# Weight forms of a Winograd-style convolution: one sum moved to TensorE, the others and all low parts to VectorE

## The edit

The form t0+2 t1+4 t2 is summed on TensorE: three plain float32 matmuls of the raw taps with 1, 2 and 4 times the identity, into one of the three PSUM banks that sample 0 leaves free; ScalarE and VectorE read it there. GpSimd builds the three scaled identities and has no weight work left; t0+t2 and the low parts of t0 and t2 go to VectorE. The high and low parts of t0 and t2 are one instruction each instead of two, and so are those of the sum and the difference. The scales -1/2, -1/6 and 1/6 leave the weights and go into the output sums, whose tensor_tensor operations become scalar_tensor_tensor.

```diff
--- before.py
+++ after.py
@@ -290,14 +290,15 @@
 
         w_bufs = [at.cut(f"w_raw{i}", [128, TAPS, 2 * D]) for i, at in enumerate((*raw_at, h_raw))]
         w_raw = [w_bufs[i] for i in RAW_OF]
-        w_sum = y_raw.cut("w_sum", [128, 3, 2 * D])
+        w_sum = y_raw.cut("w_sum", [128, 2, 2 * D])
         w_ends = g_raw.cut("w_ends", [128, 2 * D])
-        w_minus, w_plus, w_two = w_sum[:, 0], w_sum[:, 1], w_sum[:, 2]
+        w_plus, w_minus = w_sum[:, 0], w_sum[:, 1]
+        eyes = y_raw.cut("eyes", [128, TAPS, 128])
 
         consts_in, norm_in, ones_set = sem("c_consts_in"), sem("norm_in"), sem("c_ones_set")
         w_in = [sem(f"w_in{i}") for i in range(3)]
-        w_ends_ready, w_signs, w_twos, w_hi, w_lo, w_lo_ends = (
-            sem(x) for x in ("w_ends_ready", "w_signs", "w_twos", "w_hi", "w_lo", "w_lo_ends"))
+        w_ends_ready, w_signs, w_twos, w_hi, w_lo, eyes_set = (
+            sem(x) for x in ("w_ends_ready", "w_signs", "w_twos", "w_hi", "w_lo", "eyes_set"))
         zeros_set, x_in = sem("zeros_set"), [sem(f"x_in{i}") for i in range(2)]
         diff_ready, stream_ready, mix_ready, s_hi, s_lo = (
             sem(x) for x in ("diff_ready", "stream_ready", "mix_ready", "s_hi", "s_lo"))
@@ -314,6 +315,14 @@
         SUMS = 8
         FREED = 1, 3, 4, 7, 8
 
+        def ends(tile):
+
+            return tile[:, 0::TAPS - 1]
+
+        def two_bank(w):
+
+            return bank[NF + w % (8 - NF)]
+
         def conv_bank(s, i):
 
             return bank[(NF * s + i) % 8]
@@ -327,7 +336,6 @@
                 prior = [v for v in range(w) if RAW_OF[v] == i]
                 if prior:
                     sp.wait_ge(w_lo, 3 * (prior[-1] + 1))
-                    sp.wait_ge(w_lo_ends, 2 * (prior[-1] + 1))
                 for k, name in enumerate(("W1T", "W2T")):
                     sp.dma_start(w_raw[w][:, :, k * D:(k + 1) * D], a[name][:, w]).then_inc(w_in[i], 16)
 
@@ -386,14 +394,11 @@
                 act.wait_ge(w_in[RAW_OF[w]], 32 * (RAW_OF[:w].count(RAW_OF[w]) + 1))
                 if w == NW - 1:
                     act.wait_ge(w_lo, 3 * w)
-                    act.wait_ge(w_lo_ends, 2 * w)
-                for f, src in ((0, raw[:, 0]), (4, raw[:, 2])):
-                    act.activation(conv_w[0][:, w, f], src, ACT.Copy).then_inc(w_hi, 1)
+                act.activation(conv_w[0][:, w, 0::NF - 1], ends(raw), ACT.Copy).then_inc(w_hi, 1)
                 act.wait_ge(w_signs, 2 * w + 2)
-                act.activation(conv_w[0][:, w, 1], w_plus, ACT.Copy, scale=G_SCALE[1]).then_inc(w_hi, 1)
-                act.activation(conv_w[0][:, w, 2], w_minus, ACT.Copy, scale=G_SCALE[2]).then_inc(w_hi, 1)
-                act.wait_ge(w_twos, 2 * w + 2)
-                act.activation(conv_w[0][:, w, 3], w_two, ACT.Copy, scale=G_SCALE[3]).then_inc(w_hi, 1)
+                act.activation(conv_w[0][:, w, 1:3], w_sum, ACT.Copy).then_inc(w_hi, 1)
+                act.wait_ge(w_twos, w + 1)
+                act.activation(conv_w[0][:, w, 3], two_bank(w)[:], ACT.Copy).then_inc(w_hi, 1)
                 if w in FIRST:
                     high(FIRST.index(w))
             act.wait_ge(consts_in, 3 * 16)
@@ -416,7 +421,12 @@
         def _(pool):
             pool.memset(neg_half[:], -0.5).then_inc(ones_set, 1)
             pool.memset(eps[:], LN_EPS).then_inc(ones_set, 1)
-            pool.wait_ge(ones_set, 2)
+            for k in range(TAPS):
+                pool.memset(eyes[:, k], 0.0).then_inc(ones_set, 1)
+            pool.wait_ge(ones_set, 2 + TAPS)
+            for k in range(TAPS):
+                pool.affine_select(out=eyes[:, k], in_=eyes[:, k], compare_op=ALU.not_equal, fill=float(2 ** k), base=0,
+                                   pattern=[[-1, 128]], channel_multiplier=1).then_inc(eyes_set, 1)
 
             def streams(k):
 
@@ -430,17 +440,8 @@
                 pool.wait_ge(diff_ready, k + 1)
                 pool.tensor_tensor(stream[:, :, 1], stream[:, :, 3], stream[:, :, 1], ALU.subtract).then_inc(stream_ready, 1)
 
-            for w in range(NW):
-                raw = w_raw[w]
-                pool.wait_ge(w_in[RAW_OF[w]], 32 * (RAW_OF[:w].count(RAW_OF[w]) + 1))
-                wait(pool, w_signs, 2 * w)
-                pool.tensor_tensor(w_ends, raw[:, 0], raw[:, 2], ALU.add).then_inc(w_ends_ready, 1)
-                for i, (f, tap) in enumerate(((0, 0), (4, 2))):
-                    pool.wait_ge(w_hi, NF * w + i + 1)
-                    pool.tensor_tensor(conv_w[1][:, w, f], raw[:, tap], conv_w[0][:, w, f].bitcast(F32), ALU.subtract
-                                       ).then_inc(w_lo_ends, 1)
-                if w in FIRST:
-                    streams(FIRST.index(w))
+            for k in range(2):
+                streams(k)
 
             def inv_std(i, n, out):
                 pool.wait_ge(mv_ready[i], T * n + T)
@@ -480,17 +481,22 @@
             for w in range(NW):
                 raw = w_raw[w]
                 dve.wait_ge(w_in[RAW_OF[w]], 32 * (RAW_OF[:w].count(RAW_OF[w]) + 1))
+                wait(dve, w_signs, 2 * w)
+                dve.tensor_tensor(w_ends, raw[:, 0], raw[:, 2], ALU.add).then_inc(w_ends_ready, 1)
+                dve.wait_ge(w_ends_ready, w + 1)
                 wait(dve, w_lo, 3 * w)
-                dve.scalar_tensor_tensor(w_two, raw[:, 1], 2.0, raw[:, 0], ALU.mult, ALU.add).then_inc(w_twos, 1)
-                dve.wait_ge(w_ends_ready, w + 1)
                 dve.tensor_tensor(w_plus, w_ends, raw[:, 1], ALU.add).then_inc(w_signs, 1)
                 dve.tensor_tensor(w_minus, w_ends, raw[:, 1], ALU.subtract).then_inc(w_signs, 1)
-                dve.wait_ge(w_twos, 2 * w + 1)
-                dve.scalar_tensor_tensor(w_two, raw[:, 2], 4.0, w_two, ALU.mult, ALU.add).then_inc(w_twos, 1)
-                for i, (f, src) in enumerate(((1, w_plus), (2, w_minus), (3, w_two))):
-                    dve.wait_ge(w_hi, NF * w + i + 3)
-                    dve.scalar_tensor_tensor(conv_w[1][:, w, f], src, G_SCALE[f], conv_w[0][:, w, f].bitcast(F32),
-                                             ALU.mult, ALU.subtract).then_inc(w_lo, 1)
+                dve.wait_ge(w_hi, 3 * w + 1)
+                dve.tensor_tensor(conv_w[1][:, w, 0::NF - 1], ends(raw), conv_w[0][:, w, 0::NF - 1].bitcast(F32), ALU.subtract
+                                  ).then_inc(w_lo, 1)
+                dve.wait_ge(w_signs, 2 * w + 2)
+                dve.wait_ge(w_hi, 3 * w + 2)
+                dve.tensor_tensor(conv_w[1][:, w, 1:3], w_sum, conv_w[0][:, w, 1:3].bitcast(F32), ALU.subtract
+                                  ).then_inc(w_lo, 1)
+                dve.wait_ge(w_hi, 3 * w + 3)
+                dve.tensor_tensor(conv_w[1][:, w, 3], two_bank(w)[:], conv_w[0][:, w, 3].bitcast(F32), ALU.subtract
+                                  ).then_inc(w_lo, 1)
                 if w in FIRST:
                     mix(FIRST.index(w))
                     low(FIRST.index(w))
@@ -506,12 +512,12 @@
                 k = SUMS * n
                 dve.wait_ge(comp_done, NF * n + 1)
                 wait(dve, h_ready, n)
-                dve.tensor_tensor(y[:, 1], m1, bias12[0:TOK], ALU.add).then_inc(out_sum, 1)
+                dve.scalar_tensor_tensor(y[:, 1], m1, G_SCALE[1], bias12[0:TOK], ALU.mult, ALU.add).then_inc(out_sum, 1)
                 dve.wait_ge(comp_done, NF * n + 2)
                 dve.wait_ge(out_sum, k + 1)
-                dve.tensor_tensor(y[:, 2], m2, y[:, 1], ALU.add).then_inc(out_sum, 1)
+                dve.scalar_tensor_tensor(y[:, 2], m2, G_SCALE[2], y[:, 1], ALU.mult, ALU.add).then_inc(out_sum, 1)
                 dve.wait_ge(out_sum, k + 2)
-                dve.tensor_tensor(y[:, 1], y[:, 1], m2, ALU.subtract).then_inc(out_sum, 1)
+                dve.scalar_tensor_tensor(y[:, 1], m2, -G_SCALE[2], y[:, 1], ALU.mult, ALU.add).then_inc(out_sum, 1)
                 dve.wait_ge(comp_done, NF * n + 3)
                 dve.tensor_tensor(y[:, 0], m0, y[:, 2], ALU.add).then_inc(out_sum, 1)
 
@@ -520,9 +526,9 @@
                 k = SUMS * n
                 dve.wait_ge(comp_done, NF * n + 4)
                 dve.wait_ge(out_sum, k + 4)
-                dve.tensor_tensor(y[:, 0], m3, y[:, 0], ALU.add).then_inc(out_sum, 1)
-                dve.scalar_tensor_tensor(y[:, 1], m3, 2.0, y[:, 1], ALU.mult, ALU.add).then_inc(out_sum, 1)
-                dve.scalar_tensor_tensor(y[:, 2], m3, 4.0, y[:, 2], ALU.mult, ALU.add).then_inc(out_sum, 1)
+                dve.scalar_tensor_tensor(y[:, 0], m3, G_SCALE[3], y[:, 0], ALU.mult, ALU.add).then_inc(out_sum, 1)
+                dve.scalar_tensor_tensor(y[:, 1], m3, 2.0 * G_SCALE[3], y[:, 1], ALU.mult, ALU.add).then_inc(out_sum, 1)
+                dve.scalar_tensor_tensor(y[:, 2], m3, 4.0 * G_SCALE[3], y[:, 2], ALU.mult, ALU.add).then_inc(out_sum, 1)
                 dve.wait_ge(comp_done, NF * n + 5)
                 dve.wait_ge(out_sum, k + 7)
```

(13 more changed lines are left out.)

## The program it belongs to

```python
def _conv1d(x, W, b):                      # K = 12, stride 2, PAD = 5
    y = lax.conv_general_dilated(x, W, window_strides=(2,), padding=((PAD, PAD),), ...)
    return y + b[None, :, None]
y1 = jnp.transpose(_conv1d(x, W1, b1), (0, 2, 1))
y2 = jnp.transpose(_conv1d(x, W2, b2), (0, 2, 1))
x_out = y1 * jax.nn.sigmoid(adpfactor * y2)
...                                        # layernorm with gamma and beta
return jax.nn.silu(x_out)
```

## The kernel as it stood

| what | value |
|---|---|
| median of three runs (lowest, highest) | 2282.99 us (2280.62, 2283.34) |
| the profiled execution's own time | 2283.31 us |
| its span | 2281.6 us |
| TensorE (PE) busy | 2140.7 us, 94% |
| VectorE (DVE) busy | 1749.2 us, 77% |
| ScalarE (ACT) busy | 974.4 us, 43% |
| GpSimd (POOL) busy | 891.0 us, 39% |
| the convolution's 3840 products (L587): busy, idle before them | 902.1 us, 48.0 us |
| mean granted TensorE clock, share of full speed | 0.974 |

### One profiled run, no edit

One profiled execution on the slowest core, in us unless ns is written; L12 is line 12 of the kernel. 1 busy time (PEld: TensorE's weight loads), 2 busy tenths in 40 slices (PEclk: granted clock), 3 DMA queues, 4 the chain that ended last, 5 costly groups with the idle time before them and its releaser, 6 DMA issues. The chain is left out here.

```text
span 2281.6 us, 28820 instructions
## 1 busy us (share of the span) xinstructions
PE 2140.7 (94%) x10820; PEld 1800.0 (79%) x10820; DVE 1749.2 (77%) x2412; ACT 974.4 (43%) x1235; POOL 891.0 (39%) x923
## 2 busy tenths in 40 slices
PE   3899999999999999689999997799999989997999
PEld 2677777777777777578888886688878877887999
DVE  8876677677666677688888885477879989997776
ACT  2211111111111111145565663677569976654554
POOL 6533333333333333255444442222233323223554
PEclk8999999999999999889999998899999999998999
DMA  3211111111111111222322222477547767777983
GB/s 114 60 41 41 41 41 41 41 42 49 45 41 41 41 41 35 71 73 82 102 82 88 97 75 68 160 252 252 231 179 284 283 257 294 283 260 276 310 308 107
DMA packets 88942, 298.34 MB, mean 131 GB/s; under 512 B 10562, under 2 KB 50754, under 8 KB 77282
## 3 DMA queue, kind: packets, MB, share of 16 engines
q1 hardware_dynamic: 88384, 296.22, 37.5%
q10 hardware_dynamic: 418, 0.26, 0.1%
HBM read 159.74 MB, written 136.70 MB: 130 GB/s over the span
## 5 line engine op out<-in xcount | busy, mean ns | idle before, releaser
L587 PE MATMUL conv_bank<-conv_w,s_part 128*125 128x512 f32 x3840 | 902.1, 397 | 48.0 <-DVE conv_w L492 23.2
L587 PEld LDWEIGHTS conv_bank<-conv_w,s_part 128*125 128x125 f32 x3840 | 717.8, 187 | 231.8 <-DVE conv_w L492 25.9
L1413 PE MATMUL ffn_pair<-x_part,gu_w 128*128 128x500 f32 x2592 | 596.1, 392 | 24.7 <-POOL x_part L1273 14.7
L1413 PEld LDWEIGHTS ffn_pair<-x_part,gu_w 128*128 128x128 f32 x2592 | 489.4, 190 | 131.3 <-POOL x_part L1273 16.1
L427 POOL TENSOR_TENSOR stream<-x_raw 128x252 f32<-128x252 f32 x320 | 219.2, 720 | 349.3 <-DVE s_part L477 349.3
L1273 POOL TENSOR_TENSOR x_part<-x_full,x_part 128x1000 fp32r<-128x1000 f32 x72 | 185.7, 2579 | 398.5 <-ACT x_full L1206 355.9
L382 ACT ACTIVATE s_part<-stream 128x1260 fp32r<-128x1260 f32 x64 | 80.4, 1257 | 425.1 <-PE conv_bank L587 400.1
L477 DVE TENSOR_TENSOR s_part<-stream,s_part 128x1260 fp32r<-128x1260 f32 x64 | 94.2, 1471 | 194.1 <-ACT s_part L382 194.1
L1571 PE MATMUL down_bank<-down_w,o_part 128*125 128x256 f32 x1728 | 205.7, 282 | 14.5 <-DVE o_part L1559 14.5
L1571 PEld LDWEIGHTS down_bank<-down_w,o_part 128*125 128x125 f32 x1728 | 205.5, 187 | 14.9 <-DVE o_part L1559 14.9
L903 PE MATMUL att_bank<-qkv_w,xnT 128*125 128x256 f32 (+1 forms) x1152 | 214.7, 345 | 0.0
(11 more groups left out here) (179 smaller groups left out, 2861.3 us busy)
## 6 DMA issues: line engine op xcount, KB each, us to landing
g_dram<-g SPq DMA_DIRECT2D x24, 1500.0 KB, 5.9
g<-g_dram SPq DMA_DIRECT2D x24, 1500.0 KB, 6.2
o_dram<-g SPq DMA_DIRECT2D x21, 1500.0 KB, 5.9
x_raw<-in_xT SPq DMA_DIRECT2D x128, 187.5 KB, 2.5
h_dram<-h SPq DMA_DIRECT2D x64, 336.0 KB
h_rows<-h_dram SPq DMA_DIRECT2D x64, 336.0 KB
gs_dram<-gs SPq DMA_DIRECT2D x24, 750.0 KB, 3.9
gs_rows<-gs_dram SPq DMA_DIRECT2D x24, 750.0 KB, 7.4
```

Source lines behind the costliest of these rows:

```text
L587: mm = pe.matmul(conv_bank(s, i)[0:TOK], s_part[a_][:, c, ph, POS[i], grp:grp + TOK], conv_w[b_][:, w, POS[i]], start=(first and j == 0), ...
L1413: mm = pe.matmul(dst, gu_w[a_][:, c, w0:w0 + 128], parts[b_][:, c], start=(c == 0 and i == 0), stop=(c == CH - 1 and i == 2))
```

## A guess before measuring

Steady convolution was taken as TensorE-bound, the start before 88 us as set by VectorE's weight chain. 19 us saved, less 2 to 4 (streams) and perhaps 1 to 3 (TensorE), was put at 16 net: 2267 us, range 2259 to 2277.

## Timing with the edit

Change in run time: -0.96%.

The changed kernel takes 2260.81 us (2258.74 to 2263.14) against 2283.16 us before: 22.4 us less, a ratio of 0.9904 with a 95% interval of 0.9887 to 0.9921. The forecast was faster, 2267 us with a range of 2259 to 2277.

What follows compares the result with a forecast made beforehand.

Steps and rivals of the forecast that it cites:

- VectorE's chain sets the start of the second sample, and what follows moves rigidly: At the start, VectorE's eight groups of weight forms set when sample two starts; everything behind should move rigidly with it.
- VectorE is slow because GpSimd runs beside it: In an undisturbed 7.5 us group, VectorE's 1.60 and 3.86 us run beside GpSimd, whose weight work the change removes.
- The new group costs 5.1 us, so eight groups give 19 us: VectorE's weight group was estimated at 5.1 us instead of 7.5, saving 2.4 us in each of eight, 19 us.
- The first product of the convolution starts near 18 us: At the front, GpSimd builds streams without waiting behind weights; first product near 18 us instead of 23, within the same gain.
- The input streams that GpSimd adds up still slow VectorE, 2 to 4 us back: The streams still slow VectorE's sums in two or three weight groups, taking back 2 to 4 us.
- TensorE's three new float32 products a group take 1 to 3 us back: Three float32 products add 3.0 us; TensorE needs about 6.8 us a group, taking perhaps 1 to 3 us back.
- The strongest way to the other side: TensorE stays at the lower clock: At the start, TensorE needs 6.5 + 5.2 us a group and sets the pace; time near 2295; slower given 0.05.

## Review

### Why the prediction was right, and where it fell short

**Main cause: the chain of eight groups of weight forms on VectorE, which starves TensorE at the start, became 22.4 us shorter (52.6 us instead of 75.0 from its first weight operation to its last low part; a group with no streams beside it takes 4.95 us, against 7.5 in two such groups before), and everything behind it moved forward by the 21.9 us by which sample 1 starts earlier (88.0 to 66.0 us).** The measured gain is 22.4 us. Two things shorten the group, about equally. GpSimd no longer works beside VectorE: with the change made but the sum left on VectorE, the group took 6.1 us and the kernel 2273.5 us, 10 us under before, although VectorE then works on 5,120 columns a group instead of 3,584. And the sum on TensorE takes VectorE's list down to 4,096 columns, worth the other 12.7 us. The first half is a net figure: the old list took 4.5 us in a group beside which GpSimd stood idle, so GpSimd's company cost 3.0 us a group, and VectorE doing GpSimd's work itself costs only 1.6.

- *VectorE's chain sets the start of the second sample, and what follows moves rigidly.* Right. The last product of the convolution moved by 21.9 us too. TensorE's wait for low weight parts went from 23.2 us to none. At its very end, though, VectorE's groups are not what is waited for last: behind the last group VectorE now stands idle for 0.57 us until GpSimd's streams are ready, which had waited for x, loaded behind the last weights. (Before, it stood idle there for 1.0 us, by the profile until gamma and beta were loaded.) By this trace, shortening the last two groups alone any further should bring nothing; no run tried it.
- *VectorE is slow because GpSimd runs beside it.* Right, shown from both sides. Taking GpSimd's two subtractions a group out of the kernel before, with VectorE's instructions untouched, shortened the group to 5.5 us and the kernel to 2269.7 us. Putting three idle GpSimd operations beside four groups of the kernel after lengthened those from 4.95 to 6.6 us and the kernel by 8.1 us.
- *The new group costs 5.1 us, so eight groups give 19 us.* The group came close (4.95 us), and eight times the measured 2.55 us make 20.4 us, against 22.4 us that the chain lost. That the product comes so close is partly luck: only two of the eight groups took 7.5 us before. Counted from one group's first operation to the next one's, with any stream work between, the saving ran from 0.5 us (the seventh group, beside whose low parts GpSimd had stood idle before too) to 4.3 us (the first, with the first streams behind it).
- *The first product of the convolution starts near 18 us.* It started at 19.4, 3.8 us earlier than before instead of 5.
- *The input streams that GpSimd adds up still slow VectorE, 2 to 4 us back.* **This deduction failed:** the streams ran beside the groups before as well, so their cost is in both kernels and must not be taken off again. The last group lies beside them in both: 9.1 us before (73.69 to 82.79), 6.2 us after (54.69 to 60.87), a gain of 2.9 us, above the undisturbed 2.55.
- *TensorE's three new float32 products a group take 1 to 3 us back.* **This deduction failed as well.** The group on TensorE measured 6.0 us, not 6.8, and that is indeed more than VectorE's 4.95; but sample 1 waits for its streams, which follow VectorE's last groups and the x load behind the last weights, and TensorE is done 0.65 us ahead of them: that is all it had to spare. With the sum cut from three products to one, sample 1 started no earlier (66.4 us against 66.0). The forecast gain of 16 us is 19 less the mildest ends of both deductions, 2 and 1; their middles would have given 14. Without the two the sum would have read 2264, 3 us from the measured time.
- *The strongest way to the other side: TensorE stays at the lower clock.* It did not. The first 15 products were slow (6.2 us), but the float32 products then filled the gaps between groups, and from 30 to 60 us the granted clock was 1.00 (2.4 GHz), where it had been 0.72 with TensorE starved. With one float32 product a group instead of three, TensorE was busy for 23.9 us of that stretch at 0.94; with none, and the sum on VectorE, for 18.0 us at 0.87.

### What to carry to other kernels

Before counting columns, look at what runs beside a slow operation: the same instruction took 0.68 or 1.6 to 1.75 us here, and moving a neighbour's work onto the busier engine made that engine's chain shorter. An engine that only waits for the chain can take over a piece of it free of charge, so long as its own list per step does not outlast the chain by more than the slack at the end (here 6.0 us a group against 4.95, with 0.65 us to spare). And take off a forecast gain only costs that are new: a disturbance that stands in both kernels is already in both measurements.

### What the runs showed of the hardware

- In these rows VectorE and GpSimd take turns rather than share. With three idle GpSimd operations put beside each of four groups of the kernel after, VectorE's 1,024-column subtraction kept its 1.21 us with a GpSimd operation issued beside it, which then spanned 1.90 us, and the next VectorE operation waited (1.92 instead of 1.22 us). The Trainium skill, "SBUF — State Buffer", section "Who interferes with whom", describes the pair of ports that the two have in common as an exclusive lock on which the loser blocks; the trace agrees. The cost per GpSimd operation depends on where it falls: the three lengthened VectorE's operations by 0.70, 0.24 and 0.72 us in one group, 0.55 us each on average (1.66 over three), against the 0.8 to 1 us that had been forecast from the kernel before.
- The low part that reads its sum from PSUM took 0.68 us with GpSimd's load beside it, while its neighbours with two inputs in SBUF were lengthened. The same section says that a VectorE instruction with at most one SBUF input, outside the two-port modes, does not contend; the trace agrees with its 0.68 us. The sum on TensorE thus not only shortens VectorE's list, it leaves one of its operations that GpSimd did not lengthen: beside the streams of the last group, the low part took 1.20 us when it read SBUF (in the run with the sum on VectorE) and 0.68 us from PSUM.
- A plain float32 product of 512 columns is recorded as two matmuls, and three of them lengthened TensorE's group from 3.44 us (15 at 0.229 us, the steady rate of 131 in 30 us) to 6.02, 0.86 us each at the full clock, 3.8 times a float32r product. The Trainium skill, "FP8 and Floating Point Precision", section "TensorE Precision Notes", gives true float32 four passes; the trace comes near that with 3.8.
